# Level 1's loop with the fold's low part made first, and level 1's edge layers 1 to 3 as plain fp32 matmuls

### What does this kernel compute?

```python
x = x + _L0_ffn_ref(_L0_cond_ref(x, cond_512, ...), L0_ffn_A, L0_ffn_B, L0_ffn_Wr)        # level 0
x = x + _L1_ffn_ref(_L1_cond_ref(x, cond_512, ...), L1_ffn_qweight, L1_ffn_scales, ...)    # level 1

def _layer(x, style, w, b, mw, mb, typ):             # per sample; x is [32, 64, 1024]
    s = style @ mw.T + mb
    weight = SCALE * w * s[:, None, :, None]
    weight = weight * rsqrt(sum(weight * weight, axis=(2, 3)) + EPS)[:, :, None, None]
    # 'same': 3 taps; 'upsample': transposed conv, stride 2, then a 4-tap blur;
    # 'downsample': 4-tap blur, then conv, stride 2
    ...
# cond: the four layers ('same', 'upsample', 'same', 'downsample'), every weight of a sample its own
# level 0 ffn: 16 of 64 rank-16 adapters chosen per row;  level 1 ffn: x @ dequantized int4 weight + bias
```

### What does the change do?

Three things change. In `second_step` VectorE runs `dve_fold3` (r_lo, the low part of fold 3's result) before the first `dve_layer1` instead of after it. Level 1's edge layers 1, 2 and 3 use the plain fp32 operands that level 0 uses (layer 0 keeps its split operands); with that the splits of the edge tiles (w2, turn, down on ScalarE, VectorE and GpSimd, and the side tiles on VectorE) go, and one flat copy of `down` on ScalarE is new. The clearing of `side2` (`memset` of `edge[2]`) stands before edge step 0 instead of in step 2.

```diff
@@ second_step, VectorE
                 c = i + AHEAD
                 dve_turn(v, i, bufs)
+                dve_fold3(v, c, bufs)
                 dve_layer1(v, c, 0, bufs)
-                dve_fold3(v, c, bufs)
                 dve_layer1(v, c, 1, bufs)
                 dve_fold2(v, c, bufs)
@@ TensorE's edge layers (head_edge_tensor, now for both levels)
-        def head_edge_tensor(pe, s, layer):
+        def plain_edge_tensor(pe, L, s, layer):
...
-            pe.wait_ge(S.edge_ready, layer + 1)
-            if layer in (0, 2):
+            pe.wait_ge(S.edge_ready, 4 * L + layer + 1)
+            if L and layer == 0:
+                rounded = lambda w: (lambda i: w[:, :, i:i + 3, :].rearrange("p s j b -> p s (j b)"))
+                last = products(sides(prod_ps[0], 3), (0, 1), tiles(w1_hi), tiles(w1_lo), rounded(s.edge_hi), rounded(s.edge_lo))
+            elif layer in (0, 2):
...
-                pe.wait_ge(S.down_wide, 1)
-                w = s.down[:, :, :].rearrange("p q c -> p (q c)")
+                pe.wait_ge(S.wide_down, 1) if L else pe.wait_ge(S.down_wide, 1)
+                w = s.down_flat if L else s.down[:, :, :].rearrange("p q c -> p (q c)")
@@ the split version of level 1, removed
-        def edge_tensor(pe, L, s, layer):
...
-            elif layer == 1:
-                for m in range(2):
-                    last = products(sides(prod_ps[m], 2), (2 * m, 2 * m + 1), tiles(s.turn_hi), tiles(s.turn_lo), part(s.edge_hi, 1, 2), part(s.edge_lo, 1, 2))
-            elif layer == 2:
-                last = products(sides(prod_ps[0], 3), (0, 1), tiles(s.w2_hi), tiles(s.w2_lo), part(s.edge_hi, 2, 3), part(s.edge_lo, 2, 3))
-            else:
-                for side in range(2):
-                    one = lambda w: (lambda i: w[3][:, side, i, :])
-                    last = products(prod_ps[1][:, side * B:(side + 1) * B], (2 + side, 1 + side, side), windows(s.down_hi), windows(s.down_lo), one(s.edge_hi), one(s.edge_lo))
-        def edge_vector(v, L, s, step):
...
-            def parts(k):
-                everything = lambda w: w[k][:, :, :, :].rearrange("p s j b -> p (s j b)")
-                link(v, V.tensor_copy(everything(s.edge_hi), everything(s.edge)))
-                low(everything(s.edge_lo), everything(s.edge), everything(s.edge_hi)).then_inc(S.edge_ready, 1)
...
@@ GpSimd
             blur_turn(pool, 1, set1)
-            for group in ("turn", "down"):
-                blurred_lo(pool, 1, set1, group)
@@ ScalarE
-            edge_tiles(1, set1)
+            act.wait_ge(S.down_blurred, 1)
+            nc.scalar.activation(set1.down_flat[:, :], flat2(set1.down), ACT.Identity).then_inc(S.wide_down, 1)
             act_nibbles(act, 0, 4)
@@ VectorE
             dve_layer1(v, c, 1, slot(c))
-            edge_vector(v, 1, set1, 0)
+            nc.vector.memset(set1.edge[1][C:P, 0, 0, :], 0.0)
+            nc.vector.memset(set1.edge[1][0:C, 1, 2, :], 0.0)
+            nc.vector.memset(set1.edge[2][:, :, :, :], 0.0)
+            plain_edge_vector(v, 1, set1, 0)
...
-            edge_vector(v, 1, set1, 1)
+            plain_edge_vector(v, 1, set1, 1)
             dve_fold_start(v, c + 1, slot(c + 1))
-            raw_lo(v, 1, set1, "w2")
```

More of the change, by code:

```diff
@@ L95, in program @@
         S.tiles_cleared = sem("tiles_cleared")
+        S.wide_down = sem("wide_down")
         S.sides_cleared = sem("sides_cleared")
@@ L239, in setup_edges @@
             s.x_edge = T("x_edge", [P, 2, B, 4])
[L240 to L252, removed]
+            if L:
+                s.edge_hi, s.edge_lo = T("side_hi0", [P, 2, 4, B], F32R), T("side_lo0", [P, 2, 4, B], F32R)
+                s.down_flat = T("down_flat", [P, 5 * C])
+            s.edge = [T("side0", [P, 2, 4, B]), T("side1", [P, 2, 3, B]), T("side2", [P, 2, 4, B])]
+            s.scaled, s.turned = T("side_scaled", [P, 2, 3, B]), T("side_turned", [P, 2, 2, 2, B])
         mod_b = lambda s, l: s.cols[:, l:l + 1]
@@ L410, in sums @@
                 return last
-            pe.wait_ge(S.edge_ready, layer + 1)
-            if layer in (0, 2):
+            pe.wait_ge(S.edge_ready, 4 * L + layer + 1)
[3 more added lines that the diff above has]
+            elif layer in (0, 2):
                 if layer:
-                    pe.wait_ge(S.w2_loaded, 16)
+                    pe.wait_ge(S.w2_loaded, 16 * (L + 1))
                 raw = s.w2_raw if layer else s.w1_raw
@@ L418, in head_edge_tensor @@
             elif layer == 1:
-                pe.wait_ge(S.turn_blurred, 1)
+                pe.wait_ge(S.turn_blurred, L + 1)
                 w = s.turn[:, :, :].rearrange("p q c -> p (q c)")
@@ L429, in head_edge_tensor, with plain_edge_vector @@
             last.then_inc(S.edge_done, 1)
-        def head_edge_vector(v, s, step):
+        def plain_edge_vector(v, L, s, step):
             V = nc.vector
@@ L441, in head_edge_vector @@
             if step == 0:
-                v.wait_ge(S.edges_loaded, 16)
+                v.wait_ge(S.edges_loaded, EDGES_LOADED[L])
+                if L:
+                    v.wait_ge(S.edges_copied, 1)
                 for side in range(2):
@@ L445, in head_edge_vector @@
                                            wide(style_tab[:, 0, :], 4), ALU.mult)
+                if L:
+                    flat = lambda w: w[:, :, :, :].rearrange("p s j b -> p (s j b)")
+                    link(v, last)
+                    link(v, V.tensor_copy(flat(s.edge_hi), flat(s.edge[0])))
+                    last = low(flat(s.edge_lo), flat(s.edge[0]), flat(s.edge_hi))
                 last.then_inc(S.edge_ready, 1)
             if step == 1:
[L448 to L451, removed]
+                v.wait_ge(S.edge_done, 4 * L + 1)
+                v.wait_ge(S.tables_ready, L + 1)
+                link(v, V.scalar_tensor_tensor(out=six(s.scaled), in0=blocks(prod_ps[0], 6), scalar=1.0 if L else SCALE, in1=wide(scale1, 6), op0=ALU.mult, op1=ALU.mult))
                 for side, rows, src, dst in ((0, lo_half, slice(0, 3), slice(0, 3)), (0, hi_half, slice(0, 2), slice(1, 3)),
@@ L456, in head_edge_vector @@
             if step == 2:
-                v.wait_ge(S.edge_done, 2)
+                v.wait_ge(S.edge_done, 4 * L + 2)
                 for m in range(2):
@@ L468, in head_edge_vector @@
             if step == 3:
-                v.wait_ge(S.edge_done, 3)
+                v.wait_ge(S.edge_done, 4 * L + 3)
                 link(v, V.scalar_tensor_tensor(out=six(s.scaled), in0=blocks(prod_ps[0], 6), scalar=SCALE, in1=wide(scale3, 6), op0=ALU.mult, op1=ALU.mult))
@@ L472, in head_edge_vector @@
             if step == 4:
-                v.wait_ge(S.edge_done, 4)
+                v.wait_ge(S.edge_done, 4 * L + 4)
                 link(v, V.tensor_tensor(cond_edge[:, :, :], blocks(prod_ps[1], 2), wide(demod_tab[:, 3, :], 2), ALU.mult))
@@ L607, in inner_vector @@
                 V.tensor_scalar(bias4[:, :], bias4[:, :], bias_of(s, 3), None, ALU.add).then_inc(S.bias4_ready, 1)
-        def edge_tensor(pe, L, s, layer):
[L612 to L618, removed]
-            elif layer == 1:
-                for m in range(2):
-                    last = products(sides(prod_ps[m], 2), (2 * m, 2 * m + 1), tiles(s.turn_hi), tiles(s.turn_lo), part(s.edge_hi, 1, 2), part(s.edge_lo, 1, 2))
-            elif layer == 2:
-                last = products(sides(prod_ps[0], 3), (0, 1), tiles(s.w2_hi), tiles(s.w2_lo), part(s.edge_hi, 2, 3), part(s.edge_lo, 2, 3))
-            else:
-                for side in range(2):
-                    one = lambda w: (lambda i: w[3][:, side, i, :])
-                    last = products(prod_ps[1][:, side * B:(side + 1) * B], (2 + side, 1 + side, side), windows(s.down_hi), windows(s.down_lo), one(s.edge_hi), one(s.edge_lo))
-            last.then_inc(S.edge_done, 1)
@@ L630, in edge_vector @@
-        def edge_vector(v, L, s, step):
[L632 to L636, removed]
-            def parts(k):
-                everything = lambda w: w[k][:, :, :, :].rearrange("p s j b -> p (s j b)")
-                link(v, V.tensor_copy(everything(s.edge_hi), everything(s.edge)))
-                low(everything(s.edge_lo), everything(s.edge), everything(s.edge_hi)).then_inc(S.edge_ready, 1)
[L643 to L676, removed]
-                        last = V.tensor_tensor(s.edge[2][rows, side, dst, :], s.scaled[rows, side, src, :], wide(s.bias2, src.stop - src.start, rows), ALU.add)
-                    link(v, last)
-                V.tensor_tensor(s.edge[2][lo_half, 0, 0, :], s.edge[2][lo_half, 0, 0, :], s.edge2[lo_half, :], ALU.add)
-                link(v, V.tensor_tensor(s.edge[2][hi_half, 1, 3, :], s.edge[2][hi_half, 1, 3, :], s.edge2[hi_half, :], ALU.add))
-                parts(2)
-            if step == 3:
-                v.wait_ge(S.edge_done, 4 * L + 3)
-                six = lambda ap: ap[:, :, :, :].rearrange("p s j b -> p (s j) b")
```

(45 more changed lines are left out.)

### Where does the old version spend its time?

How to read it: one execution, slowest core, us unless ns; L and a number is a source line. 1 busy time by engine, 2 the same in 40 slices (tenths; PEclk the granted TensorE clock), 3 DMA queues, 4 the chain that set the end, 5 groups by cost and what they waited for, 6 DMA issues and landing times.

```text
span 926.1 us, 14642 instructions
## 1 busy us (share of the span) xinstructions
PE 915.6 (99%) x5024; PEld 824.7 (89%) x5024; DVE 494.0 (53%) x1078; ACT 409.2 (44%) x764; POOL 92.4 (10%) x115
## 2 busy tenths in 40 slices
PE   7999999999999999999999999999999999999998
PEld 6889889899899899898898898988998999998998
DVE  7885434334345245244254365587665566666555
ACT  5943323423333343244243235386545565655540
POOL 0000000000000000000000030312111121111121
PEclk9999999999999999999999999999999999999999
DMA  8801101101101102011011011333122221122111
GB/s 286 274 11 59 68 23 45 68 17 51 47 21 68 45 23 68 23 45 68 23 45 68 23 57 69 41 128 101 69 80 81 91 91 68 68 76 83 69 69 69
DMA packets 33132, 64.29 MB, mean 69 GB/s; under 512 B 11728, under 2 KB 14032, under 8 KB 33104
## 3 DMA queue, kind: packets, MB, share of 16 engines
q1 hardware_dynamic: 24032, 30.90, 11.0%
q0 software_dynamic: 9072, 33.03, 9.5%
HBM read 47.14 MB, written 16.78 MB: 69 GB/s over the span
## 4 chain that ended last, share of the span: by engine, by line
PE 92%; DVE 4%; ACT 2%; issue 1%; DMA 0%; DVEq 0%; ACTq 0%
PE conv_ps L180 9%; PE conv_ps L182 9%; PE conv_ps L181 9%; PE fold_ps L786 6%; PE prod_ps L976 5%; PE prod_ps L977 5%; PE prod_ps L978 5%; PE prod_ps L943 5%; PE prod_ps L945 5%; PE prod_ps L944 5%; PE prod_ps L1052 4%; PE prod_ps L1051 4%; PE fold_ps L751 3%; PE turn_ps L897 3%; PE turn_ps L945 2%; PE turn_ps L943 2%
## 5 line engine op out<-in xcount | busy, mean ns | idle before, releaser
L166 DVE TENSOR_TENSOR h_lo<-conv_ps,h_hi 64x512 fp32r<-64x512 f32 x128 | 88.3, 690 | 47.2 <-ACT h_hi L850 46.1
L180 PE MATMUL conv_ps<-h_hi,e_hi 128*128 128x512 f32 x256 | 103.7, 405 | 0.6 <-DVE h_lo L166 0.5
L181 PE MATMUL conv_ps<-h_lo,e_hi 128*128 128x512 f32 x256 | 101.8, 398 | 0.0
L182 PE MATMUL conv_ps<-h_hi,e_lo 128*128 128x512 f32 x256 | 101.7, 397 | 0.0
L870 ACT ACTIVATE cond<-conv_ps,bias,demod_tab 128x510 f32<-128x510 f32 x64 | 49.8, 778 | 102.6 <-PE conv_ps L182 102.5
L976 PE MATMUL prod_ps<-b_hi,xt 128*128 128x512 f32 x240 | 93.5, 389 | 0.0
L977 PE MATMUL prod_ps<-b_lo,xt 128*128 128x512 f32 x240 | 93.4, 389 | 0.0
L978 PE MATMUL prod_ps<-b_hi,xt 128*128 128x512 f32 x240 | 93.4, 389 | 0.0
L943 PE MATMUL prod_ps<-a_hi,xt 128*128 128x384 f32 x240 | 81.1, 338 | 0.0
L945 PE MATMUL prod_ps<-a_hi,xt 128*128 128x384 f32 x240 | 81.1, 338 | 0.0
L944 PE MATMUL prod_ps<-a_lo,xt 128*128 128x384 f32 x240 | 81.0, 338 | 0.0
(11 more groups left out here) (301 smaller groups left out, 2160.3 us busy)
## 6 DMA issues: line engine op xcount, KB each, us to landing
x_in<-in_x SPq DMA_DIRECT2D x64, 128.0 KB, 2.7
res<-in_x POOLq DMA_DIRECT2D x16, 512.0 KB, 3.5
x_after_first<-res POOLq DMA_DIRECT2D x16, 512.0 KB, 2.9
x_in<-x_after_first SPq DMA_DIRECT2D x64, 128.0 KB, 2.7
res<-x_after_first POOLq DMA_DIRECT2D x16, 512.0 KB, 3.5
out_x<-res POOLq DMA_DIRECT2D x15, 512.0 KB, 3.0
a_raw<-in_adapter_in SPq DMA_DIRECT2D x8, 544.0 KB, 8.7
b_raw<-in_adapter_out SPq DMA_DIRECT2D x8, 512.0 KB, 12.2
```

Of the source, the lines that this page charges most:

```text
L166: return nc.vector.tensor_tensor(out, whole, hi.bitcast(F32), ALU.subtract)
L180: nc.tensor.matmul(out, hi(w), moving_hi(i), start=(i == 0), stop=False)
L181: nc.tensor.matmul(out, hi(w), moving_lo(i), start=False, stop=False)
L182: last = nc.tensor.matmul(out, lo(w), moving_hi(i), start=False, stop=(i == n - 1))
```

### What were the times without the change?

| what | value |
|---|---|
| time, median of 3 | 926.48 us (926.36 to 927.63) |
| profiled execution: its own time, its span | 927.74 us, 926.1 us |
| TensorE busy (matmul) | 915.6 us, 99% |
| VectorE, ScalarE, GpSimd busy | 53%, 44%, 10% |
| mean granted TensorE clock | 0.998 |
| waits of TensorE's matmuls, 560 to 900 us | conv_ps for h_lo 0.5 us (once, at 618.33 us); prod_ps for side_lo 0.3 us (once, at 640.64 us) |
| edge layer 1, from its first matmul's start to the next group's | level 0 plain 0.99 us (21.03 to 22.02); level 1 split 1.39 us (625.40 to 626.79) |
| edge layer 2, the same | level 0 plain 0.95 us (26.64 to 27.59); level 1 split 0.65 us (638.12 to 638.77) |

### What was predicted before the run?

The prediction took TensorE, busy for 99% of the span, to set the time. Its terms, 2.5 + 1.2 + 1.6 + 0.1 + 0.3 = 5.7 us, gave 920.8 us, range 919.3 to 923.4 us.

### What happened to the run time?

About level: a run takes 0.34% less time than it did.

| | kernel before | changed kernel |
|---|---|---|
| median of 7 | 926.47 us (926.25 to 927.66) | 923.25 us (922.99 to 924.11) |
| ratio, 95% interval | | 0.9966 [0.9956, 0.9975] |
| profiled execution: its own time, span | 927.74, 926.1 us | 923.16, 921.5 us |
| mean granted clock of it | 0.998 | 1.000 |
| TensorE busy | 915.6 us, 99% | 910.3 us, 99% |

The change makes the kernel 0.34% faster: 3.2 us of the median.

What follows compares the result with a forecast made beforehand.

Steps and rivals of the forecast that it cites:

- the first mechanism: Level 1's loop: with r_lo made first, ready about 0.4 us sooner, fold 2's weight load no longer waits 0.21 us per step.
- clock term: Behind edge layer 3: the 3.3 us at half clock after the 32-column matmuls was expected to vanish, gaining 1.6 us.
- loop term: Level 1's loop: removing fold 2's wait for r_lo over 12 steps was to gain 2.5 us.
- The opposite fear: Each plain group lets the clock fall, two falls of 1.6 us more; loop gains nothing; about 928.4 us; chance of slower 0.02.
- Edge layer 3: Level 1's edge layer 3: the plain form takes 1.26 us instead of holding TensorE 2.47 us, gaining 1.2 us.
- Edge layers 1 and 2: Level 1's edge layers: layer 1 gains 0.4 us and layer 2 loses 0.3 us, 0.1 us in the sum.
- Before 622 us: Fewer splits before 604 us shorten the 0.5 us wait at 618 us, clearing side2 partly gives it back: 0.3 us gained.
- the prediction's terms for it: Edge part: 1.2 us from layer 3, 1.6 us clock, 0.1 us layers 1 and 2, 0.3 us from fewer splits.

### Why was the prediction right, and where its sum was not?

The prediction gave 920.8 us with a range of 919.3 to 923.4 us; the kernel took 923.25 us against 926.47 us before. The direction and the first mechanism were right, but the gain was 3.2 us where 5.7 us were forecast. The measured time lies 0.15 us inside the upper end of the range; with a term of 1.6 us in the sum that the median never held, that it lies inside at all is in part luck. That term, a clock term, is most of the missing 2.5 us.

**The main cause of the gain: a low part that came too late in the loop.** In level 1's loop TensorE is never short of work, but the weight load of fold 2 (the second of the two folds that make a pair's weights) waited 0.2 us in each of 12 steps for r_lo, because VectorE did 1.4 us of h_lo, the low part of layer 1's result, first. With the order alone changed the kernel took 924.19 us instead of 926.28 us: 2.1 us of the 3.2 us. The Trainium skill's page "TensorE: Matmul & The Clock Gate", section "Architectural detail: the array is 16× 32×32, not 1× 128×128", says that ScalarE and VectorE take their queues strictly in order. The trace agrees: in the kernel before r_hi was finished at 704.08 us, and r_lo began only at 704.56 us, when h_lo ahead of it was through.

**The size of the loop term.** 2.5 us were forecast, by the waits of the weight loads (0.21 us a step). The starts of the matmuls moved by 2.04 us in 12 steps, 0.17 us each. So a small part of each wait cost nothing; that it lies under the product that still runs, because the weight load runs ahead of its matmul, was argued and not tested. In this loop the start-to-start distance of the matmuls is the measure, and the wait of the weight load was above it.

**The clock term, 1.6 us, is the step that failed.** The prediction took the 3.3 us at half clock behind edge layer 3 as part of the kernel's time, brought about by 18 short matmuls with 32 columns, and expected the change to remove it. It did vanish between the two profiled executions (1.55 us there), but the median never had it. The profiled execution of before took 927.74 us where the median was 926.48 us, and its mean clock was 0.998. Of 22 further executions of the kernel before, 15 showed a clock of 1.000 and took 925.6 to 926.5 us; 7 showed 0.998 and took 927.5 to 928.2 us. A profiled execution with the same split layer and only the loop's order changed went through this stretch at full clock. With the plain layer's 32-column matmuls issued twice, 24 records in a row, the clock stayed full there as well. The opposite fear, two more falls behind the plain groups, did not come true either: all 7 executions of the changed kernel showed 0.999 or 1.000. Both numbers that should have warned, the 927.74 us and the 0.998, stood in the table of the kernel before. Which executions meet a fall, and where, was not settled. In two profiled executions with plain layers it lay at 14.5 us, behind 1.9 us in which TensorE waited for VectorE; in another a wait of 1.59 us at the same place brought none. Nor is it excluded that the split layers make a fall likelier: 12 of 33 executions with them showed 0.998 or less, against 4 of 29 with the plain ones. The Trainium skill's page "TensorE: Matmul & The Clock Gate", section "What's actually happening", says that the point at which the clock goes up at the start of a kernel varies from one execution to the next, since it depends on when the first matmul falls. The traces agree for this rise: in the profiled execution of the changed kernel the convolution matmuls from 12.20 us on still start 0.43 us apart, in that of the same kernel with the loop's old order they are 0.24 us apart from 11.91 us on, and up to there the two have the same code.

**Edge layer 3: the work saved is right, the gain is not.** 1.2 us were forecast from 18 fp32r matmuls turning into 6 plain ones (12 records). TensorE's time did fall, from 2.47 us with its wait to about 1.3 to 1.4 us, but only 0.5 us of it moved the end. The convolution behind it needs h_lo of the pair just folded. That hangs on a chain of 5.1 us from the end of fold 2 over ScalarE (eviction of the folded weights, then scaling and rounding) to VectorE, which this layer does not touch. The layer had filled the time of that chain. With the layer's matmuls issued twice the wait of 0.58 us vanished and 0.6 us of about 1.3 us of added work showed; with four of the six left out the wait grew to 1.45 us and the time stayed at 923.28 us.

**Edge layers 1 and 2.** The forecast was 0.4 us gained and 0.3 us lost. Layer 1 saved 0.65 us, which a wait of 0.53 us for h_lo at 628.62 us took back. Layer 2 lost nothing: 0.51 us to the next start, and 0.1 us more on the matmul behind. The 0.95 us read from level 0 held a wait that is none of the layer's own: in the kernel before the weight load of the next convolution waited 0.43 us there for h_lo, until 27.59 us.

**Before 622 us.** A wait at 618 us was forecast to shorten, and the earlier clearing of side2 to take a part of that back: 0.3 us gained. It came out at 0.5 us. GpSimd's splits of turn and down are gone; in the kernel before, VectorE's unpacking of nibbles took 1.30 us beside them, now 0.67 us. TensorE's wait at 618 us is no longer there, which gives 0.74 us. The clearing of side2, now in front of r_lo, stands, with its 0.27 us, in the chain to a new wait of 0.32 us at 621.35 us.

The edge part as a whole, with the loop's old order kept, gave 925.34 us instead of 926.28 us: 0.9 us, where the prediction's terms for it summed to 3.2 us.

### What carries over to other kernels?

- Where one engine is busy for 99% of the span, look at its weight loads too: here a wait of 0.2 us in every step of a loop showed there and not as idle time of the matmuls, and putting one short operation of another engine first removed it.
- Before a saving in a layer is counted, follow what the next large operation waits for. If its operand comes from a chain that the layer does not touch, the saving is worth only the slack between the two.
- Compare the profiled execution's own time with the median before a term is taken from it. What only the longer executions show, as the stretch at half clock here, is no part of the median.

### What did the runs show of the hardware that was not expected?

The granted clock of one and the same code differs between executions: mean 1.000 in 15 and 0.998 in 7 of 22 executions of the kernel before, with medians of 926.1 and 927.8 us. In the profiled executions each fall was one stretch of a few microseconds at half clock (1.2 GHz), once at 642 us and twice at 14.5 us. The start differs too, though the profile's clock column shows 1.00 there in each: TensorE's matmuls at 12 us ran at about half pace (0.43 us from start to start) in some executions and at full pace (0.24 us) in others of the same code, and the wait for v_lo, the low part of fold 3's operand, behind them took up most of the difference (0.83 us after the slow start, 1.59 us after the fast one). A plain fp32 matmul of 32 columns took about 0.21 us (two records, 0.11 us each), against 0.34 us for the three fp32r matmuls of the split form.
